# Order of the first batch's loads, and gate and up chunks spread among the attention steps

### What is the reference?

```python
def reference(x, Wq, bq, Wk, bk, Wv, bv, Wo, bo, w_gate, w_up, w_down):   # x: (32, 2048, 1024)
    xn = layernorm(x)                                  # no scale, no shift, eps 1e-5
    # attention over frequencies: 16 heads of 64, K_TOP = 64 of F = 1025 frequencies
    q, k, v = (split_heads(xn @ W + b) for W, b in ((Wq, bq), (Wk, bk), (Wv, bv)))
    qf, kf, vf = rfft(q), rfft(k), rfft(v)             # over the 2048 tokens
    idx = top_k(abs(qf).mean(-1), 64)                  # a list of its own for each head
    score = (qf[idx].real * kf[idx].real).sum(-1) / 8
    attn = softmax(score)
    out_f = broadcast(qf.mean(axis=frequency), (16, 1025, 64))
    out_f[idx] = attn * vf[idx].real
    attn_out = merge_heads(irfft(out_f, n=2048)) @ Wo + bo
    # feed-forward: integer weights times 1/127, hidden size 3072
    h = silu(xn @ (w_gate / 127).T) * (xn @ (w_up / 127).T)
    return x + attn_out + h @ (w_down / 127).T
```

### What does the change do?

In the first batch SyncE no longer stores Wq, Wk and Wv; GpSimd casts them once more, from DRAM to DRAM, behind the casts of w_down. x has twelve places instead of eight, so tiles 8 to 11 are loaded without a wait; the identity is loaded first, and TensorE's first transposes wait for it alone. The casts of Wq, Wk, Wv begin behind tile 8 of the layer norm instead of tile 12, once all tiles of x have landed. The gather of the first batch's chosen rows, and the cast of Wo, are issued behind the cast of chunk 17 instead of behind all 24 (Wo: behind chunk 7).

In all batches one chunk stands ahead of the energies, six behind them, three behind the indices, and one each at four places from the scores to the product with Wo: fourteen among the attention steps, ten behind the inverse transform. The turned values (`vt`) and `y` go ahead of `wq` and `cm`. The product `co` over the rows of `ysel` (16 matmuls) is replaced by `ou`, sums over the chosen rows of v by 9 narrow matmuls, which become a further column of `w48`. Two tiles of chosen rows are turned ahead instead of one. The first down tile waits for VectorE's last products only ahead of its last two hidden chunks, instead of ahead of the tile.

```diff
@@ -166,40 +172,36 @@
             p.fill("qb", b, c, reads=2)
             p.fill("qi", b, c, reads=2)
             p.fill("xt", b, c)
+        chunks(b, 0, 1)
         p.fill("ea", b)
         p.fill("eb", b)
-        for hc in range(0, 6):
-            p.fill("g", b, 0, hc)
-            p.fill("u", b, 0, hc)
+        chunks(b, 1, 7)
         p.fill("ix", b)
         p.fill("um", b)
-        for hc in range(6, 9):
-            p.fill("g", b, 0, hc)
-            p.fill("u", b, 0, hc)
+        chunks(b, 7, 10)
         p.fill("xs", b, 0)
+        p.fill("xs", b, 1)
         for i in range(8):
-            if i < 7:
-                p.fill("xs", b, i + 1)
+            if i < 6:
+                p.fill("xs", b, i + 2)
             p.fill("kv", b, i, reads=2)
+        chunks(b, 10, 11)
         p.fill("st", b)
-        for hc in range(9, 10):
-            p.fill("g", b, 0, hc)
-            p.fill("u", b, 0, hc)
+        chunks(b, 11, 12)
         p.fill("at", b)
-        for hc in range(10, 11):
-            p.fill("g", b, 0, hc)
-            p.fill("u", b, 0, hc)
+        chunks(b, 12, 13)
+        p.fill("vt", b)
+        p.fill("ou", b)
+        chunks(b, 13, 14)
+        for i in range(4):
+            p.fill("y", b, i)
         p.fill("wq", b)
+        for i in range(4, 8):
+            p.fill("y", b, i)
         p.fill("cm", b)
-        p.fill("vt", b)
-        for i in range(8):
-            p.fill("y", b, i)
-        p.fill("co", b)
         for r in range(8):
             p.fill("oc", b, r)
-        for hc in range(11, 24):
-            p.fill("g", b, 0, hc)
-            p.fill("u", b, 0, hc)
+        chunks(b, 14, 24)
         for i in range(8):
             p.fill("o", b, 0, i)
         for hc in range(24):
...
@@ -401,7 +406,7 @@
     def x_stage(b, t):
         if b == 0:
-            return x_first[:, (t % 8) * 1024:(t % 8 + 1) * 1024], xs_ld[t % 8], t // 8
+            return x_first[:, (t % 12) * 1024:(t % 12 + 1) * 1024], xs_ld[t % 12], t // 12
         i = t % 2
         return xs_next[i], xs_ld[i], 2 + (b - 1) * 8 + t // 2
...
@@ -516,6 +521,8 @@
             tile = j * 8 + i
             u = begin("o", b, j, i)
             for hc in range(24):
+                if i == 0 and hc >= 22:
+                    read_out("u", b, j, hc)
                 for eta in range(2):
                     t.matmul(pw[u.slot][:, HALF[eta]], hT[:, hc, i * 128:(i + 1) * 128],
                              wd[:, hc, HALF[eta]], start=(hc == 0), stop=False)
...
@@ -579,14 +588,15 @@
                     t.wait_ge(w_ld[c], 16 * b)
                 project_q(b, c)
                 spectrum_rows(b, c)
-            energies(b)
             if b == 0:
                 read_out("t", b, 7)
             else:
                 t.wait_ge(xnT_ld, 16 * ((b - 1) * 16 + 8))
-            for hc in range(6):
+            gate_up(b, 0, 0)
+            energies(b)
+            for hc in range(1, 7):
                 gate_up(b, 0, hc)
             t.wait_ge(idx_heads, b + 1)
             u = begin("ix", b)
...
@@ -598,31 +608,62 @@
                 m = t.transpose(pwb[u.slot][:, kc * 16:(kc + 1) * 16],
                                 um[:, kc * 128:(kc + 1) * 128], identb[0:16, 0:16])
             m.then_inc(full[u.slot], 1)
-            for hc in range(6, 9):
+            for hc in range(7, 10):
                 gate_up(b, 0, hc)
             t.wait_ge(xsel_ld, 16 * 8 * (b + 1))
             chosen_turned(b, 0)
+            chosen_turned(b, 1)
             for i in range(8):
-                if i < 7:
-                    chosen_turned(b, i + 1)
+                if i < 6:
+                    chosen_turned(b, i + 2)
                 chosen_qkv(b, i)
+            gate_up(b, 0, 10)
             read_out("kv", b, 7)
             u = begin("st", b)
             t.transpose(pw[u.slot][0:8, 0:128], s_p[:], identf[:]).then_inc(full[u.slot], 1)
-            gate_up(b, 0, 9)
+            gate_up(b, 0, 11)
             t.wait_ge(attn_done, b + 1)
             u = begin("at", b)
             t.transpose(pw[u.slot][:, 0:8], s_h, identf[0:8, 0:8]).then_inc(full[u.slot], 1)
-            gate_up(b, 0, 10)
+            gate_up(b, 0, 12)
+
+            t.wait_ge(v_scaled, b + 1)
+            u = begin("vt", b)
+            for i in range(8):
+                m = t.transpose(pwb[u.slot][:, i * 128:(i + 1) * 128], v_sel[:, i, :], identb[:])
+            m.then_inc(full[u.slot], 1)
+            u = begin("ou", b)
+            for i in range(8):
+                t.matmul(pw[u.slot][:, 2 * i:2 * i + 2], v_sel[:, i, :], odd2[:, i, :],
+                         start=True, stop=True)
+            t.matmul(pw[u.slot][:, 16:32], ones[:], odd2[:].rearrange("p i a -> p (i a)"),
+                     start=True, stop=True).then_inc(full[u.slot], 1)
+            gate_up(b, 0, 13)
+
+            def through_wo(i):
+
+                u = begin("y", b, i)
+                for eta in range(2):
+                    m = t.matmul(pw[u.slot][:, HALF[eta]], at_t[:, i, :], wo[:, i, HALF[eta]],
+                                 start=True, stop=True)
+                m.then_inc(full[u.slot], 1)
             t.wait_ge(wo_ld, 16 * (b + 1))
+            read_out("vt", b)
+            for i in range(4):
+                through_wo(i)
+
+
             t.wait_ge(w48_done, b + 1)
+            read_out("ou", b)
             u = begin("wq", b)
             for c in range(8):
                 for eta in range(2):
-                    m = t.matmul(pw[u.slot][0:33, HALF[eta]], w48[:, c, 0:33],
+                    m = t.matmul(pw[u.slot][0:34, HALF[eta]], w48[:, c, 0:34],
                                  wo[:, c, HALF[eta]], start=(c == 0), stop=(c == 7))
             m.then_inc(full[u.slot], 1)
+            for i in range(4, 8):
+                through_wo(i)
             t.wait_ge(inv_ld, 16 * (b + 1))
             read_out("um", b)
...
@@ -635,49 +676,23 @@
                                  inv[:, col:col + 256], start=(i == 0), stop=(kc == kcs[-1]))
             m.then_inc(full[u.slot], 1)
-            t.wait_ge(v_scaled, b + 1)
-            u = begin("vt", b)
-            for i in range(8):
-                m = t.transpose(pwb[u.slot][:, i * 128:(i + 1) * 128], v_sel[:, i, :], identb[:])
-            m.then_inc(full[u.slot], 1)
-            read_out("vt", b)
-            for i in range(8):
-                u = begin("y", b, i)
-                for eta in range(2):
-                    m = t.matmul(pw[u.slot][:, HALF[eta]], at_t[:, i, :], wo[:, i, HALF[eta]],
-                                 start=True, stop=True)
-                m.then_inc(full[u.slot], 1)
-
-            read_out("ix", b)
-            read_out("y", b, 5)
-            read_out("y", b, 6)
-            u = begin("co", b)
-            for i in range(8):
-                if i == 7:
-                    read_out("y", b, 7)
-                for eta in range(2):
-                    m = t.matmul(pw[u.slot][64:65, HALF[eta]], oddw[:, i:i + 1],
-                                 ysel[i][:, HALF[eta]], start=(i == 0), stop=(i == 7),
-                                 tile_position=(0, 64))
-            m.then_inc(full[u.slot], 1)
-
             t.wait_ge(tsel_ld, 16 * 8 * (b + 1))
             for r in range(8):
                 h, f = r // 4, r % 4
                 at = f * 256 + h * 128
                 u = begin("oc", b, r)
                 for i in range(8):
+                    if r == 0:
+                        read_out("y", b, i)
                     for eta in range(2):
                         m = t.matmul(pw[u.slot][:, HALF[eta]], tsel[i][:, at:at + 128],
                                      ysel[i][:, HALF[eta]], start=(i == 0), stop=(i == 7))
                 m.then_inc(full[u.slot], 1)
-            for hc in range(11, 24):
+            for hc in range(14, 24):
                 gate_up(b, 0, hc)
             t.wait_ge(wd_ld, 16 * 3 * (b + 1))
             t.wait_ge(xl_done, b + 1)
             read_out("wq", b)
-            read_out("co", b)
-            read_out("u", b, 0, 23)
             for i in range(8):
                 down(b, 0, i)
             if b == 0:
...
@@ -864,24 +882,35 @@
             then(v.tensor_reduce(out=mx[:], in_=s_in, axis=AX.X, op=ALU.max))
             v.tensor_sub(s3, s_in, mx[:].unsqueeze(2).to_broadcast([8, 2, 64])) \
                 .then_inc(free[u.slot], 1)
-            gate_times_up(0, 9)
             v.wait_ge(exp_done, b + 1)
             then(v.tensor_reduce(out=esum[:], in_=s3, axis=AX.X, op=ALU.add))
             then(v.reciprocal(rsum[:], esum[:]))
             v.tensor_mul(s3, s3, rsum[:].unsqueeze(2).to_broadcast([8, 2, 64])) \
                 .then_inc(attn_done, 1)
+            gate_times_up(0, 11)
             u = filled("at", b)
             v.tensor_copy(at_p[:], pw[u.slot][:, 0:8]).then_inc(free[u.slot], 1)
             read_out("at", b)
             v.tensor_mul(v_sel, v_sel, at_p[:].unsqueeze(2).to_broadcast([128, 8, 128])) \
                 .then_inc(v_scaled, 1)
```

(135 more changed lines are left out.)

### Where does the old version spend its time?

How to read it: one execution, slowest core, us unless ns; L and a number is a source line. 1 busy time by engine, 2 the same in 40 slices (tenths; PEclk the granted TensorE clock), 3 DMA queues, 4 the chain that set the end, 5 groups by cost and what they waited for, 6 DMA issues and landing times.

```text
span 2916.6 us, 33762 instructions; the slowest of 8 cores (2868.4 to 2916.6 us)
## 1 busy us (share of the span) xinstructions
PE 2639.4 (90%) x13116; PEld 1253.6 (43%) x13116; DVE 979.4 (34%) x1444; ACT 566.4 (19%) x640; POOL 185.3 (6%) x368
## 2 busy tenths in 40 slices
PE   2870879999999989999999989999999998999999
PEld 1530424444445444444445444444445543444444
DVE  6560121236324622125423532124523452112112
ACT  4320221013103231003202322102200422100110
POOL 4000200002000020002100020001100011000000
PEclk9995889999999999999999999999999999999999
DMA  5999484338346152237447143224635335222212
GB/s 165 151 105 170 114 165 133 134 134 220 97 126 151 55 184 94 94 107 199 153 117 178 44 140 141 93 101 156 193 109 165 78 98 184 81 100 83 80 63 97
DMA packets 162707, 368.32 MB, mean 126 GB/s; under 512 B 67446, under 2 KB 67574, under 8 KB 161398
## 3 DMA queue, kind: packets, MB, share of 16 engines
q1 hardware_dynamic: 138934, 274.91, 32.2%
q0 software_dynamic: 7488, 45.11, 9.7%
q10 hardware_dynamic: 16128, 46.14, 4.0%
HBM read 311.59 MB, written 90.45 MB: 138 GB/s over the span
## 4 chain that ended last, share of the span: by engine, by line
PE 83%; DVE 6%; another core or an unknown queue 5%; DMA 2%; issue 2%; ACT 1%; POOL 0%; SPq 0%; DVEq 0%; ACTq 0%; POOLq 0%
PE pw L511 41%; PE pw L520 23%; PE pw L671 4%; PE pw L457 4%; PE pw L445 3%; PE pw L496 1%; DMA rW<-Wo_s 1%; PE pw L449 1%; DVE idx_u L825 1%; DVE rN L826 1%; DVE max L824 1%; PE pw L523 1%; DVE rH L818 1%; PE pw L563 1%
## 5 line engine op out<-in xcount | busy, mean ns | idle before, releaser
L511 PE MATMUL pw<-xnT,rS 128*128 128x512 bf16 x6144 | 1344.3, 381 | 97.1 <-DMA rS<-gu_s 91.0
L511 PEld LDWEIGHTS pw<-xnT,rS 128*128 128x128 bf16 x6144 | 602.3, 98 | 832.3 <-issue 119.2
L520 PE MATMUL pw<-rW,rH 128*128 128x512 bf16 x3072 | 673.5, 379 | 12.7 <-DVE rH L818 12.7
L818 DVE TENSOR_TENSOR rH<-pw,rH 128x1024 bf16<-128x1024 f32 x192 | 235.0, 1224 | 908.9 <-PE pw L511 815.2
L1033 ACT ACTIVATE rH<-pw 128x1024 bf16<-128x1024 f32 x192 | 196.6, 1024 | 1423.0 <-PE pw L511 1332.7
L520 PEld LDWEIGHTS pw<-rW,rH 128*128 128x128 bf16 x3072 | 299.9, 98 | 377.1 <-issue 16.4
L935 DVE SCALAR_TENSOR_TENSOR rN<-pw,rN 128x1024 f32<-128x1024 f32 x64 | 78.3, 1224 | 547.9 <-PE pw L523 547.9
L457 PE MATMUL pw<-rH,rW 128*128 128x512 bf16 x512 | 116.9, 381 | 2.4 <-issue 2.4
L445 PE MATMUL pw<-rH,rW 128*128 128x342 bf16 x512 | 114.6, 311 | 4.0 <-ACT rH L992 3.5
L671 PE MATMUL pw<-rF 128*128 128x512 bf16 x512 | 111.2, 379 | 0.0
L992 ACT CAST rH<-pw 128x768 bf16<-128x768 f32 x32 | 25.3, 800 | 348.8 <-DVE rN L940 281.2
(11 more groups left out here) (169 smaller groups left out, 1548.1 us busy)
## 6 DMA issues: line engine op xcount, KB each, us to landing
rS<-gu_s SPq DMA_DIRECT2D x192, 512.0 KB, 3.7
rN<-x SPq DMA_DIRECT2D x112, 512.0 KB, 3.7
out<-rN ACTq DMA_DIRECT2D x64, 512.0 KB, 2.7
rW<-wd_s SPq DMA_DIRECT2D x12, 2048.0 KB, 15.4
rW<-W_s SPq DMA_DIRECT2D x24, 768.0 KB, 17.8
gu_s<-gu POOLq DMA_DIRECT2D x24, 512.0 KB, 12.3
xn_s<-rN ACTq DMA_DIRECT2D x48, 256.0 KB, 2.1
rH<-x SPq DMA_DIRECT2D x16, 512.0 KB, 6.9
```

The source lines that it names most:

```text
L511: m = t.matmul(pw[u.slot][:, HALF[eta]], gw[buf][:, g, dc, :], xnT[:, dc, at:at + 512], start=(dc == 0), stop=(dc == 7))
L520: t.matmul(pw[u.slot][:, HALF[eta]], hT[:, hc, i * 128:(i + 1) * 128], wd[:, hc, HALF[eta]], start=(hc == 0), stop=False)
L818: v.tensor_mul(hT[:, hc, :], pw[u.slot][:, :], hT[:, hc, :]) \
```

### What were the times without the change?

| what | value |
|---|---|
| time before, median of 3 | 2912.46 us (2892.1 to 2914.31) |
| the profiled execution: its time, its span | 2918.18 us, 2916.6 us |
| span of the eight cores | 2868.4 to 2916.6 us |
| TensorE busy | 2639.4 us (90% of the span) |
| VectorE, ScalarE, GpSimd busy | 979.4, 566.4, 185.3 us |
| granted TensorE clock, mean of the slowest core | 0.971 |
| TensorE idle ahead of gate and up matmuls (L511), all batches | 97.1 us, of it 91.0 on a load of a chunk |
| TensorE idle ahead of down matmuls (L520), eight stages | 12.7 us, on VectorE's L818 |
| DMA engines, window 80 to 400 us | nearly every slice 90% busy or more; GpSimd's queue 62.9% of them, SyncE's 25.1% |
| casts of the 24 gate and up chunks, issued | from 104.1 to 292.5 us |
| busy share of TensorE in the first seven slices of 73 us | tenths: 2 8 7 0 8 7 9; granted clock in tenths 9 9 9 5 8 8 9 |

### What happened to the run time?

Change in run time: -4.0%.

The changed kernel takes 2791.86 us (median), the kernel before 2907.58 us over the same chips: ratio 0.9597, 95% interval 0.9539 to 0.9655, so 4.0% faster. The forecast was 2767 us; the gain is 116 us and not 140 (145 from the 2912.46 us that the forecast started from). (The ratios here leave out runs in a slower state of the chip, which hits every kernel of this study alike.)

A forecast was written before the change was run, and what follows sets the result against it. TensorE, 90% busy, was taken as the bound, leaving only idle time to win: first batch 98, later batches 48, down stages 8, sum 154, less 9 for PSUM waits, 145 us; so 2767 us, between 2730 and 2825.

The forecast's parts named there:

- 75 us for taking out the stores of Wq, Wk and Wv: First batch, ahead of the fifth gate and up chunk: without the eight stores, about 75 of 91 us idle go.
- the ways to slower: First batch: gather behind Wo's cast, second cast delaying w_down and chunk loads; new waits, about 2945 us; chance of slower 0.02.
- 16 us for each of the three later batches: Each later batch: roots' wait 5.1 us, softmax 7, replaced product and reordered neighbours about 4; three batches 48 us.
- 8 us for all down tiles: Down stages: they start without most of their wait, about 8 us in all.
- 10.97 us without a known releaser at the softmax: Softmax stage of each later batch: a 10.97 us stretch with no known releaser, of which 7 counted as won.
- premise that only idle time can be won: Whole kernel: TensorE is 90% busy, so the change can win only its idle time, most in the first batch.
- Wo: 8 us forecast: First batch: the 12.07 us wait for Wo mostly goes, covered by two more chunks of 6.95 us each: 8 us.
- The start: 7 us forecast: Start of the first batch: more places for x and earlier casts give some 7 us.
- 98 and the down tiles' share: First batch about 98 us: stores 75, Wo 8, start 7, fewer slow-clock matmuls 8; down stages about 8 in all.

### Why the prediction came out as it did

**The main cause: the order of the steps, not the stores.** With the new order alone, and all loads, stores and casts of the first batch as before, the kernel took 2826.41 us against 2898.86, 2.4% less; the whole change gave 4.0%. The order makes each later batch some 24 us shorter: the three took 2018.2 us before, 1946.8 us after and 1948.4 us with the order alone (median of the eight cores). The first batch became 31 us shorter by the order alone, 782.0 to 751.1 us. What the order leaves of the gain, 44 us on the slowest core and 17 us in the medians, lies with the first batch's loads, and 13 us of it with the earlier start; it is not the stores of Wq, Wk and Wv, since with them put back the kernel still took 3.7% less than before. How the rest divides among the earlier casts, the places for x and the earlier gather no run shows.

**The step that failed: 75 us for taking out the stores of Wq, Wk and Wv.** The prediction read the wait of 91 us for the fifth chunk as the price of these stores, and counted 75 of them as won. The wait itself was read rightly: it fell to 13 us, and with the stores put back it was 61 us again. But the stores were paid for with a second cast of the same matrices, and the sum had no term for that. It is one DMA of 60.0 us that begins just where the inverse transform's rows are stored. The DMA engines took a packet of the cast and a packet of the stores in turn, 32 of either in 10 us, but the cast's have some 32 KB and the stores' 2 KB. These stores then took up to 57.2 us instead of at most 12.3, the two places for the rows stayed full, and TensorE stood still for 52.9 us. The prediction did name this cast, but only among the ways to slower, and against the loads of w_down and chunks. On balance this part was worth about nothing: with the stores put back and no second cast the kernel took 0.35% longer than the changed one, inside the intervals, and with the stores replaced by the second cast on the kernel before, and nothing else changed, it took 0.9% longer. With the second cast spread over the second half of the first batch, the kernel took 2757.67 us, 5.2% less than before: so about 1.2% of the time is the price of the cast's place.

**The later batches: right in mechanism, too small in size.** The prediction gave 16 us for each of the three later batches and 8 us for all down tiles, 54 us for the later batches. Measured were 71 us. In the last batch of the profiled cores, read from TensorE's rows and not run one by one, the parts are: the wait for ScalarE's roots ahead of the energies 4.7 us, the two softmax waits 1.4 and 6.8 us, the chunk behind the second 2.9 us (granted clock 0.71 before, 1.00 after), the energies themselves 1.4 us (5.1 to 3.6), the replaced product (`co`) and the waits beside it 3.6 + 2.5 less 0.4 for its substitute and 1.5 of new waits, the down tiles 3.2 us: 24.6 us, where that batch is 23.3 us shorter. The chain of waits before showed 10.97 us without a known releaser at the softmax, and the prediction took 7 of them; TensorE's own rows say what it waited there, and what the slower clock cost afterwards. So the prediction's premise that only idle time can be won was too narrow: TensorE's busy time fell as well, from 2639.4 to 2611.1 us.

**Wo: 8 us forecast, nothing won.** Two more chunks stand ahead of the first use of Wo, but the wait is 13.7 us where it was 12.1. From the load's issue to the end of the work that covers it were 25.6 us before and 28.5 us after, since the new chunks stand where waits stood; and the load itself took 41.9 us instead of 37.3. Why it took longer stays open: a cast of w_down began beside it in both kernels, 7 us after its issue before and 10.5 us after the change.

**The start: 7 us forecast, 13.2 measured** (81.7 to 68.5 us to the first transform). TensorE's first transposes no longer wait 29 us for the last of the constants and biases, and start at 13.2 us. The earlier casts and the places for x are in this number too, and were not run apart.

**The total.** The forecast was 145 us and the gain 116: the first batch with its start gave 47 us where 98 and the down tiles' share stood, the later ones 71 where 54 stood. The two errors have opposite signs, so the nearness of the total is in good part luck and says little for the reading. (The 2945 us named as the way to slower don't follow from their own parts either: 2767 + 91 + 60 is 2918 us.)

### What carries over to other kernels?

When a transfer is taken off a critical stretch and its bytes are moved elsewhere, price the new place as carefully as the old: which small stores and loads are issued while the bulk DMA runs, in packets of what size, and how many buffers stand behind them. A long wait shows what ends last, not what the time falls to without it: here the spectrum's stores, the gather and the rows' stores were close behind, and with the stores of Wq, Wk and Wv taken out alone the 91 us came back in three parts (21, 33 and 44 us). Waits of 1 to 7 us that recur in every batch add up, and the longer of them cost more than they look: the chunk behind the wait of 6.82 us took 9.96 us instead of 7.08, while the one behind the wait of 1.41 us took 7.07. Independent matmuls that fill the wait save both.

### What did the hardware show?

A small store beside a bulk cast got its turns packet for packet, and so few bytes. The queues of the changed kernel from 380 to 390 us (packets, MB, share of 16 engines; the cast is in GpSimd's queue, q0, the stores are in SyncE's, q1):

```profile
q0 software_dynamic: 32, 1.05, 95.9%
q1 hardware_dynamic: 32, 0.07, 1.9%
```

Both queues got 32 packets in these 10 us, two for each of the 16 engines if they are spread evenly, but a packet of the cast has some 32 KB and one of the stores some 2 KB. The counts are the same in each 10 us from 370 to 410 us, so a turn of an engine takes some 5 us. A store of 256 KB is 128 such packets, eight turns, so some 40 us by an estimate from these counts; and from 361 to 370 us, ahead of the stores' first packet, only packets of the cast began, 32 of them. Of the two stores issued right behind the cast (360.54), at about 362 and 363.5 us, the first took 50.8 us and the second 57.2 us, until the cast had landed (420.5). Over the 60 us SyncE's queue had 4.0% of the engines and GpSimd's 90.7%. With the same bytes in eight pieces, each issued when the one before has landed, the longest such store took 21.0 us: each time a piece ran out, SyncE's queue had the engines nearly to itself, as from 380 to 386 us, when 364 of its packets passed beside 24 of the cast's queue.

The Trainium skill, in "DMA: Bandwidth & Descriptors", section "Queues, rings and completion order", states that each engine goes round the queues that have work, packet by packet. The trace agrees, with 32 packets of either queue in each of those stretches of 10 us. Fair turns in packets are no fair share in bytes where the packets differ in size.
